# Graph attention and tensor-product message passing: coefficients made inside the first attention pass, products kept apart and summed on TensorE

## The diff under test

The gathers, transposes and multiplications of `edge_attr_9` leave `step_tables`. The host now hands the attributes over by partition; in the first attention pass ScalarE loads them, makes eleven of the 13 coefficient columns and the scaled second terms, VectorE makes the two columns of two terms, and they are stored by chunk. The message pass loads them by half rings (8 chunks) along with the chunks, which also changes how far SyncE looks ahead in the ring from 3 to 10, and ScalarE copies 39 coefficients to PSUM in each step ahead of its squares. The product of 768 becomes two of 384, one of them in SBUF (`third`), which TensorE adds by three more matmuls, 128 wide. VectorE's second add goes, and what it adds to `mtab` comes after the step's products are released to TensorE. The step records are packed into one word. `attr_p` is zero-padded; `coef_groups(nt)` is `ceil_div(nt * C, T)`, 66 groups; `HALF` is 8.

```diff
@@ -264,7 +257,7 @@
                 if k >= 2:
                     pool.wait_ge(tr, C * (k - 1))
-                for buf, tab in ((rows_d, "dst_t"), (rows_w, "ew_t"), (rows_a, "attr_t")):
+                for buf, tab in ((rows_d, "dst_t"), (rows_w, "ew_t")):
                     pool.indirect_dma_start(out=buf[:, k % 2, :], out_offset=None, in_=env[tab],
                                             in_offset=bass.IndirectOffsetOnAxis(ap=t_i[:, k:k + 1], axis=0))\
...
@@ -279,13 +272,9 @@
             for w in range(REC):
                 sp.dma_start(raw[0:1, w, BACK:BACK + NBLK * P], env["rec_d"][w].rearrange("k p -> (k p)").unsqueeze(0))\
                     .then_inc(bin_, 16)
-            for k in range(NBLK):
-                q = k % 2
-                cols = slice(k * R, (k + 1) * R)
-                sp.wait_ge(coz, NCOEF * (k + 1))
-                sp.dma_start(env["coef_d"][:, cols, :], o_co[:, q, :, :]).then_inc(st[q], 16)
-            for q in range(2):
-                sp.wait_ge(st[q], 16 * ((NBLK + 1 - q) // 2))
+            sp.wait_ge(rp, 1)
+            sp.dma_start(env["mrec_d"], mrec[:, :]).then_inc(mst, 16)
+            sp.wait_ge(mst, 16)
         @block.tensor
         def _(pe):
...
                     e = slice(r * P, (r + 1) * P)
                     pe.transpose(ps[r][:, 1, :], rows_dl[:, e], ident[:, :])
-                    pe.transpose(ps[r][:, 2, :], rows_w[:, q, e], ident[:, :])
-                    for a in range(9):
-                        dst = ps[r][:, 3, :] if a == 8 else pa[2 * (n % 2) + a // 4][:, a % 4, :]
-                        last = pe.transpose(dst, rows_a[:, q, a * R + r * P:a * R + (r + 1) * P], ident[:, :])
-                    last.then_inc(tr, 1)
+                    pe.transpose(pw[r][:, 0, :], rows_w[:, q, e], ident[:, :]).then_inc(tr, 1)
         @block.scalar
         def _(act):
             for n in range(NBLK * C):
...
-                if k and r == 0:
-                    act.wait_ge(coz, NCOEF * k)
-                for h in range(2):
-                    act.activation(o_at[:, 4 * h:4 * h + 4, :, r], pa[2 * (n % 2) + h][:, :, :], ACT.Copy).then_inc(atc, 1)
-                act.wait_ge(ev, 2 * (n + 1))
-                act.activation(o_at[:, 8, :, r], ps[r][:, 3, :], ACT.Copy).then_inc(atc, 1)
-                if r == C - 1:
-                    act.wait_ge(atc, 3 * (n + 1))
-                    if k >= 2:
-                        act.wait_ge(st[k % 2], 16 * (k // 2))
-                    for col, a, w in single:
-                        act.activation(o_co[:, k % 2, :, col], at(a), ACT.Copy, scale=w).then_inc(coz, 1)
+                act.activation(wr[:, here].rearrange("p (n r) -> p n r", r=C)[:, :, r], pw[r][:, 0, :], ACT.Copy).then_inc(ew, 1)
...
-                    dve.wait_ge(st[q], 16 * (k // 2))
-                dve.wait_ge(atc, 3 * C * (k + 1))
-                for (i, kk), t in terms.items():
-                    if len(t) == 2:
-                        (j, w), (j2, w2) = t
-                        buf = second[:, two % N_TWO, :]
-                        dve.tensor_scalar(buf, at(4 + j2), w2, None, ALU.mult).then_inc(tw, 1)
-                        two += 1
-                        dve.wait_ge(tw, two)
-                        dve.scalar_tensor_tensor(out=o_co[:, q, :, coef_column(kk, i)], in0=at(4 + j), scalar=w, in1=buf,
-                                                 op0=ALU.mult, op1=ALU.add).then_inc(coz, 1)
             dve.wait_ge(bin_, 16 * REC)
             N = NBLK * P
             chunk_at, slot_at, block_at = (lambda d, w=w: raw[0:1, w, BACK + d:BACK + d + N] for w in range(REC))
-            dve.tensor_copy(rec[0:1, 0, :], block_at(0)).then_inc(rp, 1)
-            dve.scalar_tensor_tensor(out=rec[0:1, 2, :], in0=block_at(-2), scalar=float(MASK + 1), in1=chunk_at(0),
+            dve.scalar_tensor_tensor(out=mrec[0:1, :], in0=block_at(-2), scalar=float(MASK + 1), in1=chunk_at(0),
...
@@ -795,20 +755,27 @@
             if left > 0:
                 indices(nm, nq, min(left, RING))
         for j in range(n):
-            sp.wait_ge(S["slot"][j], (2 * m + q) * (16 * C) + (16 * C * (L * slot_uses(NT, j) + 1)))
+            sp.wait_ge(S["slot"][j], 16 * C * (L * slot_uses(NT, j) + 2 * m + q + 1))
+            if fetch and j % HALF == 0:
+                sp.wait_ge(fetched[j // HALF], 16 * (2 * m + q + 1))
             sp.nop(nofuse=True)
             sp.sem_inc(S["landed"], 1)
-            t = (2 * m + q) * RING + j + AHEAD
-            if static and not RING <= t < NT:
+            t = (2 * m + q) * RING + j + ahead
+            if not RING <= t < NT:
                 continue
             end = nc.values_load(lastr[0:1, bass.ds(t - RING, 1)], engines=(mybir.EngineType.SP,), min_val=0,
                                  max_val=lastr.shape[1] + P, skip_runtime_bounds_check_because=CLAMPED)
             freed(sp, end)
             sp.nop(nofuse=True)
             sp.sem_inc(S["free"], 1)
+            if fetch and (t % HALF == HALF - 1 or t == NT - 1):
+                fetch(sp, t // HALF)
     indices(0, 0, RING)
+    if fetch:
+        fetch(sp, 0)
+        fetch(sp, 1)
     indices(0, 1, RING)
     over_chunks(NT, group)
...
@@ -972,9 +951,9 @@
             def q_rows(m, q, ch):
-                b = nc.values_load(rec[0:1, 0, bass.ds(step(m, q, ch), 1)], engines=(mybir.EngineType.PE,), min_val=0,
-                                   max_val=env["NBE"] - 1, skip_runtime_bounds_check_because=CLAMPED)
-                col = b * QW
+                word = nc.values_load(rec[0:1, bass.ds(step(m, q, ch) + BACK, 1)], engines=(mybir.EngineType.PE,), min_val=0,
+                                      max_val=env["NBE"] * RING * (MASK + 1) - 1, skip_runtime_bounds_check_because=CLAMPED)
+                col = pe.compute_val((word >> 14).with_bounds(min_val=0, max_val=env["NBE"] - 1) * QW)
                 pe.wait_ge(S["ohTc"], done(m, q, NCH, ch + 1))
...
@@ -1052,6 +1031,28 @@
                 act.activation(ohf[:, u % 2, :, :], oh[:, q * T + u * C:q * T + (u + 1) * C, :],
                                ACT.Copy).then_inc(S["ohf"], 1)
+            def attributes(g):
+                if g < GC:
+                    act.dma_start(attr[:, g % 2, :, :], env["attr_p"][:, g, :, :]).then_inc(S["attr"][g % 2], 16)
+            def coefficients(g, ch):
+                if ch == 0:
+                    act.wait_ge(S["attr"][g % 2], 16 * (g // 2 + 1))
+                    if g >= 2:
+                        act.wait_ge(S["cst"][g % 2], 16 * (g // 2))
+                    for d, (_, _, (a, w)) in enumerate(double):
+                        act.activation(second[:, d, :], attr[:, g % 2, a, :], ACT.Copy, scale=w).then_inc(S["c2"], 1)
+                for col, a, w in single[2 * ch:2 * ch + 2]:
+                    act.activation(coef[:, g % 2, :, col], attr[:, g % 2, a, :], ACT.Copy, scale=w).then_inc(S["c1"], 1)
+                if ch == NCH - 1:
+                    act.wait_ge(S["c1"], len(single) * (g + 1))
+                    act.wait_ge(S["cd"], len(double) * (g + 1))
+                    act.nop(nofuse=True)
+                    act.dma_start(env["coef_d"][:, g * T:(g + 1) * T, :], coef[:, g % 2, :, :]).then_inc(S["cst"][g % 2], 16)
+                    attributes(g + 2)
             def weights_in(m, q, u):
                 if u == 0:
...
@@ -1098,10 +1099,16 @@
                         act.activation(p2, tmp[:, :, :], ACT.Exp, scale=SCALE).then_inc(S["p"], 1)
                         act.activation(pp[:, hq, :, 0:H].rearrange("p t h -> p h t"), tmp[:, :, :], ACT.Exp,
                                        scale=SCALE).then_inc(S["pp"], 1)
+                    if g < GC:
+                        coefficients(g, ch)
+            attributes(0)
+            attributes(1)
             copy_ohT(0, 0, 0)
             copy_ohT(0, 0, 1)
             turns(act, turn)
+            for q in range(2 if GC else 0):
+                act.wait_ge(S["cst"][q], 16 * ((GC + 1 - q) // 2))
         @block.vector
...
+            def two_terms(g):
+                dve.wait_ge(S["c2"], len(double) * (g + 1))
+                for d, (col, (a, w), _) in enumerate(double):
+                    dve.scalar_tensor_tensor(out=coef[:, g % 2, :, col], in0=attr[:, g % 2, a, :], scalar=w, in1=second[:, d, :],
+                                             op0=ALU.mult, op1=ALU.add).then_inc(S["cd"], 1)
             def turn(m, q, g):
                 nonlocal chunk
                 hm, hq = prev(m, q)
@@ -1302,6 +1316,8 @@
                             rescale(hm, hq, col)
                         add_sums(*was, col)
                     chain(ch, 5)
+                    if ch == LAG and g < GC:
+                        two_terms(g)
                 if g < G:
                     scores(m, q)
...
+        third = sb("third", [P, 2, C, 4, MUL])
         co_ps = c.enter_context(nc.psum_tensor("m_co_ps", [P, 2, 512], F32))
         agg = c.enter_context(nc.psum_tensor("m_agg", [P, 2, 512], F32))
```

(108 more changed lines are left out.)

41 lines of the change are left out of this document (16 added, 25 removed).

## The program it belongs to

```python
x + L0(relu(layernorm(x)))            # 12500 nodes x 128; then x + L1(relu(layernorm(x)))

# L0: two transformer convolutions, 4 heads of 32, 200000 edges sorted by dst,
#     dst = int(12500 * u**2) of uniform u
kj = k[src] + ea @ We ; vj = v[src] + ea @ We
alpha = einsum('ehc,ehc->eh', q[dst], kj) / sqrt(C)
p = exp(alpha - segment_max(alpha, dst)[dst])
out = segment_sum(vj * (p / segment_sum(p, dst)[dst]), dst) + x @ Ws + bs

# L1: a tensor product of the source row (32 scalars, 32 vectors) with edge_attr (1 + 3 + 5 numbers), summed by dst
for k, (i1, i2, io) in enumerate(INSTR):      # 5 paths
    seg = einsum('uvw,ijk,eui,evj->ewk', w[k], W3J[k], x1s, x2s) * norm[k]
    out[:, e:f] += seg
out = segment_sum(out, dst) / sqrt(10)
```

## Where the time went without the edit

| what | value |
|---|---|
| median of 3 runs | 6757.03 us (6754.56 to 6761.21) |
| profiled execution, its span | 6753.87 us, 6752.2 us |
| busy share of the span | VectorE 88%, GpSimd 68%, TensorE 66%, ScalarE 52% |
| first gathers of attention pass 0, last | 252.13 us, 2208.03 us |
| window 5500 to 6500 us: busy | VectorE 991.9 (1947 instructions), ScalarE 786.8, GpSimd 755.9 (802), TensorE 654.5 |
| one message step on TensorE (three sums, 352 wide) | 2.01 us |
| attention sums, TensorE, 136 wide | 1234.9 us for 1248 steps of three, 0.99 us a step |
| stores of coefficients in the first stage | 5, 2496 KB each |

### Its profile

The page is one execution under the profiler, slowest core; times in us unless marked ns, Lnnn a source line. Parts: engine busy times, 40 slices in busy tenths (PEclk is TensorE's granted clock), DMA queues, the critical chain, the costliest instruction groups (busy, mean ns, idle before and its releaser), DMA issues. The chain is left out here.

```text
span 6752.2 us, 132880 instructions
## 1 busy us (share of the span) xinstructions
PE 4447.8 (66%) x26486; PEld 3313.5 (49%) x26486; DVE 5912.7 (88%) x16168; ACT 3504.4 (52%) x11229; POOL 4565.0 (68%) x4814
## 2 busy tenths in 40 slices
PE   4666666777777666666677777733556666666668
PEld 3455555655666545555566666621233333333336
DVE  4678888999999867888889999978889999999996
ACT  5333344444444223334444444446677777777775
POOL 2477777777777157777777777715777777777770
PEclk7799999999999978899999999967999999999999
DMA  5433333333333343333333333333222222222222
GB/s 204 146 107 106 107 107 107 107 107 107 107 107 106 91 132 107 107 106 107 107 106 107 107 106 107 107 99 97 60 60 60 61 60 61 61 61 61 61 59 78
DMA packets 311508, 650.66 MB, mean 96 GB/s; under 512 B 94408, under 2 KB 169687, under 8 KB 309450
## 3 DMA queue, kind: packets, MB, share of 16 engines
q0 software_dynamic: 217104, 581.09, 30.3%
q1 hardware_dynamic: 82394, 48.94, 2.5%
q10 hardware_dynamic: 11232, 12.47, 0.7%
HBM read 571.58 MB, written 70.59 MB: 95 GB/s over the span
## 5 line engine op out<-in xcount | busy, mean ns | idle before, releaser
L828 POOL DMA_INDIRECT e_kv<-kv,e_idx x3126 | 2962.1, 948 | 966.6 <-issue 902.6
L1458 PE MATMUL m_agg<-m_vals,m_oh 128*128 128x352 f32 x3708 | 1257.1, 476 | 916.6 <-DVE m_vals L1515 916.5
L828 POOL DMA_INDIRECT m_hv<-h_planar,m_idx x1563 | 1474.9, 944 | 483.6 <-issue 460.2
L991 PE MATMUL e_agg<-e_vals,e_ohf 128*128 128x136 f32 x7488 | 1234.9, 304 | 472.7 <-DVE e_vals L1146 427.2
L1458 PEld LDWEIGHTS m_agg<-m_vals,m_oh 128*128 128x128 f32 x3708 | 660.2, 191 | 1513.1 <-issue 1251.8
L991 PEld LDWEIGHTS e_agg<-e_vals,e_ohf 128*128 128x128 f32 x7488 | 1011.9, 200 | 652.2 <-ACT e_vals L1058 414.7
L1069 ACT ACTIVATE e_qw<-e_q_ps 128x12 f32<-128x12 f32 x1248 | 239.4, 192 | 2003.1 <-DVE e_prod L1129 1989.5
L981 PE MATMUL e_q_ps<-qtab,e_ohT 128*128 x7488 | 1137.2, 292 | 24.3 <-ACT e_ohT L1044 23.7
L981 PEld LDWEIGHTS e_q_ps<-qtab,e_ohT 128*128 128x128 f32 x7488 | 1021.2, 204 | 37.9 <-issue 37.0
L1129 DVE TENSOR_TENSOR e_prod<-e_kv,e_q_ps 128x384 f32<-128x384 f32 x1248 | 679.5, 544 | 340.5 <-SPq L799 288.2
L970 PE MATMUL e_ohT_ps<-ident_b,e_oh 128*128 128x128 bf16 x3744 | 444.4, 230 | 726.5 <-DVE e_oh L1114 723.7
(11 more groups left out here) (182 smaller groups left out, 5806.8 us busy)
## 6 DMA issues: line engine op xcount, KB each, us to landing
e_kv<-kv,e_idx POOLq DMA_INDIRECT x3126
kv<-n_kvs POOLq DMA_DIRECT2D x28, 896.0 KB, 4.9
m_hv<-h_planar,m_idx POOLq DMA_INDIRECT x1563
n_xin<-x_p SPq DMA_DIRECT2D x28, 448.0 KB, 4.2
skip<-n_kvs POOLq DMA_DIRECT2D x28, 448.0 KB, 5.6
n_sin<-skip SPq DMA_DIRECT2D x28, 448.0 KB, 4.9
slot_coef<-o_co SPq DMA_DIRECT2D x5, 2496.0 KB, 7.7
m_co<-slot_coef ACTq DMA_DIRECT2D x78, 156.0 KB
```

Of the source, the lines that this page charges most:

```text
L828: pool.indirect_dma_start(out=ring[:, s, :], out_offset=None, in_=table, in_offset=bass.IndirectOffsetOnAxis(ap=idx[:, q * RING * C + s:q ...
L991: last = pe.matmul(agg[:, ch % 2, 0:OW], ohf[:, ch % 2, r, :], vals[:, ch % 2, r, :], start=(r == 0), stop=(r == C - 1))
L1458: last = pe.matmul(agg[:, ch % 2, 0:MW], oh[:, ch % 2, r, :], vals[:, ch % 2, r, :], start=(r == 0), stop=(r == C - 1))
```

## Expected

GpSimd's back-to-back gathers were taken to bound the message stage, VectorE counting only by its lag, with the same gather stream in both attention passes. 6757 - 38 (lag) - 60 (tables) + 4 (first attention pass) gave about 6663 us, range 6640 to 6695.

## Timing with the edit

The edit saved 1.1% of the run time.

The changed kernel took 6679.21 us (median of 4 runs, 6676.2 to 6684.2) beside 6758.75 us for the kernel before (4 runs): a ratio of 0.9886, 95% interval 0.9874 to 0.9899, which is 79.5 us less. The profiled execution took 6684.2 us, the slowest of the four, with a span of 6682.5 us.

A forecast was written before the change was run, and what follows sets the result against it.

The forecast's parts named there:

- The gathers are the floor of the message pass: Message pass: GpSimd's 1563 row gathers, 1.25 us each, run back to back, 1951 us the change doesn't touch.
- The add moved to TensorE shortens only the lag: Message pass: moving one 0.541 us add off VectorE shortens only its lag behind the last gather, minus 38 us.
- The forecast lag: End of the message pass: VectorE's last sum trails the last gather by about 20 us instead of 58.
- Why a step is 2.9 us and not 2.67: Message step: two-buffer loop of VectorE and TensorE, (2.75 + 2.9 + 0.15)/2, about 2.9 us.
- hand-over: Message step: the 0.15 us term added to VectorE's 2.75 and TensorE's 2.9 us in the two-buffer loop.
- The tables end near 40 us, minus 60: First stage: without attribute gathers, 135 transposes, coefficient operations and 2.5 MB stores, it ends near 40 instead of 99.80 us.
- The attention passes, 0 to 8 us more: First attention pass: thirteen small ScalarE and VectorE operations per eight steps, nearly all under the gathers, add 0 to 8 us.

## Looking back

### Why the prediction was nearly right, and where it was off

The prediction said 6663 us, range 6640 to 6695, faster; the kernel took 6679.21 us instead of 6758.75. The main cause of the gain is the first stage: the tables end at 36.2 us instead of 99.8, since the attribute gathers, 135 transposes, the coefficient operations and the five stores of 2.5 MB are gone from it, and what replaces them lies in the first attention pass, where GpSimd's gathers leave the other engines room. No run changed the tables alone, but the stage ended at 35.8 to 36.2 us in all four kernels without that work and at 99.8 to 100.0 us in all four with it; which part of the work took the 63.6 us was not tried. The second cause is the lag behind the last gather of the message pass, 28.4 us instead of 58.1 (the lag is the time from the start of the last gather to the start of VectorE's last sum).

The forecast was a gain of 94 us and the measured one 79.5: the lag gave 8 us less than forecast, the second attention pass took about 10 us that the forecast didn't have, and the tables gave 4 us more.

**The gathers are the floor of the message pass: right.** GpSimd issues 1563 gathers, one each 1.25 us, and from the first to the last of them it took 1950.0 us before and 1952.1 after, though VectorE lost 0.39 us of work (3.05 to 2.66 us at the least) in each of 618 steps. With only two of each chunk's three gathers the pass, from first gather to last sum, fell from 1980.5 to 1827.8 us in the changed kernel and from 2008.1 to 1909.0 us in the one before. The steps themselves had gained 81 us by the change; 28 us of it come through. The Trainium skill, "Perfetto Trace Analysis", section "What 'DMA-bound' means", names the case where the issuing engine's track is solid with DMA slices and what fills them is the making of descriptors, not the moving of data. The trace agrees that moving the data isn't what binds: from 5500 to 6500 us of the changed kernel GpSimd started 801 gathers, while the 16 DMA engines were busy for 0.24 of the time. It doesn't show the slices solid, as 0.30 us lie between any two of them, and what fills them no run here shows. The same page of the Trainium skill, section "Identifying the Most-Contended Engine", takes the occupancy of GpSimd as a fair measure of how close it is to its limit. Here the measurement differs and decides: GpSimd shows 756.2 of those 1000 us busy beside VectorE's 907.3, and is the one that sets the length: each gather brings 0.30 us that isn't counted, and fewer gathers made the pass shorter.

**The add moved to TensorE shortens only the lag: right, its size a little off.** Alone, in the kernel before, it took 29.7 us off, with the gathers unchanged and the lag at 28.0 us. Put back in the changed kernel it cost 54 us, more than the 30 it gives, because the split product makes the step 3.12 us where the old one took 3.05, and the full ring then holds the gathers by 14 us. The forecast lag was 20 us. The length of the late steps was forecast at 2.9 us and measured at 2.92 (mean of steps 500 to 617), so the step was not the error. But the forecast let the whole lag shrink, and it has a part that doesn't shrink with the step, the way of the last chunk itself: its landing, its products, its sums. In the changed kernel, early in the pass, where the steps wait for the chunks, VectorE's first product starts 3.17 us after the start of its chunk's third gather; at the end, the last product starts 5.71 us before the last sum:

```profile
4698.26 0.94 POOL L795 DMA_INDIRECT m_hv<-h_planar,m_idx  x1 [0.30 <-issue]
...
4701.43 0.56 DVE L1519 TENSOR_TENSOR m_prod<-m_hv,m_co_ps 128x384 f32<-128x384 f32 x1 [1.07 <-ACT m_co_ps L1446]
...
6558.01 0.56 DVE L1519 TENSOR_TENSOR m_prod<-m_hv,m_co_ps 128x384 f32<-128x384 f32 x1 [0.34 <-PE m_agg L1479]
```

Together 8.9 us of the 28.4, which leaves 19.5 us of steps that lie behind, close to the forecast's 20. This is an estimate from two places of one trace, and no run tried it.

**Why a step is 2.9 us and not 2.67: the mechanism right, the number helped by luck.** It was laid to TensorE's longer sums and the later release, over two buffers, as half of the sum of VectorE's step, TensorE's step and a hand-over. TensorE's six products took 2.69 us (2.9 forecast: a 128-wide one adds 0.23 us, not 0.3), VectorE's step 2.74 us (2.75 forecast). The hand-over was forecast at 0.15 us. The groups of the changed kernel with two gathers of three, window 5000 to 6300 us, show idle time ahead of the first product of each engine in 445 steps:

```profile
L1479 PE MATMUL m_agg<-m_vals,m_oh 128*128 128x352 f32 x2668 | 1041.3, 473 | 108.3 <-DVE mtab L1501 101.4
...
L1520 DVE TENSOR_TENSOR m_prod<-m_hv,m_co_ps 128x384 f32<-128x384 f32 x444 | 249.3, 561 | 83.5 <-PE m_agg L1479 41.8 <-issue 22.8 <-SPq L761 9.6
```

That is 0.24 us a step on TensorE and 0.19 on VectorE, 0.43 in all, and (2.74 + 2.69 + 0.43)/2 is 2.93, beside 2.92 measured: one term was forecast 0.2 us too long, another almost 0.3 us too short. With two gathers of three and without the three added matmuls the pass ran at 2.69 us a step instead of 2.96.

**The tables end near 40 us, minus 60: right.** They ended at 36.2, minus 63.6.

**The attention passes, 0 to 8 us more: this step failed, by the second pass.** It looked only at the coefficient operations in the first pass and put nothing for the second. Over four kernels with the changed attention code and four with the old one (one of these with the changed decoding of the record on TensorE), the first pass with its node phase took 2196.3 us in the mean (2194.9 to 2197.0) against 2193.0 (2189.6 to 2195.2). The two ranges touch, so the coefficient work with all the rest cost some 3 us, hardly more than one trace differs from another, and within the forecast. The second pass, which has no coefficient work, took 2194.6 against 2184.3 us. In its last 170 steps or so VectorE stood idle in front of its weighted values for longer, with no releaser to be seen; the waits of VectorE before, from 3929 to 4400 us, and after, from 3877 to 4350 us:

```profile
DVE e_vals L1146 <- issue: 8.7, 24, 0.4
```
```profile
DVE e_vals L1153 <- issue: 14.3, 40, 0.4
DVE e_qbx L1217 <- issue: 1.1, 5, 0.2
```

Those steps took 2.94 us instead of 2.90, the ring filled, four of the last gathers were held by up to 1.1 us each (1961.6 instead of 1955.9 us for all 1563, of which the four make some 3 us), and the lag grew. It isn't TensorE's decoding of the packed record: that alone in the kernel before left the time at 6760.2 beside 6761.5 us. Nor is it VectorE's or ScalarE's work: from the first gather of the second pass to the first of the message pass the two traces have the same 5874 instructions of VectorE and the same 3175 of ScalarE, in the same order. What of the change it is, the longer program, SyncE's relay or where the tiles lie in memory, stays open.

The sum by the stretches of the two profiled executions: -63.6 + 2.3 + 7.2 + 12.6 + 2.1 - 29.7 - 0.7 = -69.8 us; the medians differ by 79.5, since the profiled execution after lay 5.0 us above its median and the one before 4.9 us below.

### What to carry to other kernels

Before taking work off the busiest engine, look at whether another one issues without a gap from the first to the last of its stage: VectorE at 99% and GpSimd at 76% "busy" looked like a VectorE stage, but GpSimd's starts lay 1.25 us apart throughout, and of 81 us of shorter steps 28 came through. What shorter steps could give here was the lag behind the last gather, plus any time the issuing engine was held for a full ring. Work that stands in front of the first gather, as the coefficient tables did, counts in full (63.6 us), and cost some 3 us when it was moved under the gathers.

### What was not expected of the hardware

The prediction already counted 0.30 us in front of each gather; what is worth keeping is that it never goes away. In the message pass of the changed kernel the profile lists 1561 such waits of at most 0.3 us with no releaser, and with two gathers of three, where GpSimd has time to spare, no gather has less than 0.30 us in front of it either. The busy share (0.76) hides an engine that is full.

The unchanged instructions of the second attention pass took about 10 us more in every kernel that had the changed program around them (2193.1 to 2195.6 us against 2183.0 to 2186.4), a difference of 0.5% that no added operation of that pass explains: VectorE and ScalarE had the same instructions in the same order. The cause is open.
